# One of four one-hot masks per block moved from VectorE to ScalarE in the last stage of a graph network kernel

### What is the reference?

```
ei = emb[atom_z[src]];  ej = emb[atom_z[dst]]
gate = silu(edge_attr @ W1.T + b1) @ W2.T + b2 + sum(ei * (ej @ adaptW.T), -1)
msg = gate * h[dst] * (cw * node_mult[dst])
agg = segment_sum(msg, src) / clip(segment_sum(node_mult[dst], src), 1e-8)
x = x + layernorm(h + agg) * gamma + beta
```

### What was edited?

The fourth high one-hot of a block is no longer made by VectorE's comparison. ScalarE makes it in two passes of 784 elements, in the same buffer: first the absolute difference of the row of numbers and the node's high part, then `relu(1 - difference)`, which is 1 where they are equal and 0 elsewhere. The first pass for block b + 1 stands between the two passes of `high_part` for block b, the second one behind them. The scatter waits for both engines' one-hots. One semaphore is replaced by another of the same use in a branch that isn't taken, to make room.

```diff
@@ message (VectorE)
-                one_hot(b, par, 2)
+                one_hot(b, par, 2).then_inc(s["l_oh"], 1)
                 dve.wait_ge(s["dve_step"], n0 + 2)
                 v.tensor_tensor(lm[:, par, :, :], lg[:, par, :, :], bc(la[:, par, :].unsqueeze(2), [P, 4, C]), ALU.add).then_inc(s["dve_step"], 1)
-                one_hot(b, par, 3).then_inc(s["l_oh"], 1)
                 dve.wait_ge(s["dve_step"], n0 + 3)
@@ ScalarE
+            def apart(b, par):
+                act.wait_ge(s["l_mm"], b + 1)
+                a.activation(ohn[:, par, 3, :], iota_b, ACT.Abs, scale=-1.0, bias=lsrc[:, bass.ds(b * 4 + 3, 1)]).then_inc(s["l_apart"], 1)
+
+            def last_one_hot(b, par):
+                act.wait_ge(s["l_apart"], b + 1)
+                a.activation(ohn[:, par, 3, :], ohn[:, par, 3, :], ACT.Relu, scale=-1.0, bias=1.0).then_inc(s["l_last_oh"], 1)
+
-            def high_part(b, par):
+            def high_part(b, par, after=True):
                 act.wait_ge(s["l_msg"], b + LB + 1)
                 a.activation(hl[:, par, :, :].rearrange("p k (g h f) -> p (k g) h f", h=2, f=FW)[:, :, 0, :],
                              lm[:, par, :, :].rearrange("p k (g f) -> p (k g) f", f=FW), ACT.Copy, scale=1.0 / LOW).then_inc(s["l_hi"], 1)
+                if after:
+                    apart(b + 1, (par + 1) % LB)
                 act.wait_ge(s["l_lo"], b + 1)
                 act.wait_ge(s["l_sc"], b + 1)
                 a.activation(hl2[:, par, :, :, :], bc(hl[:, par, :, :].unsqueeze(3), [P, 4, C2P, 2]), ACT.Copy).then_inc(s["l_twin"], 1)
+            act.wait_ge(s["consts"], 6)
+            act.wait_ge(s["mask_ready"], 1)
+            apart(0, 0)
+            last_one_hot(0, 0)
-            with act.Fori(0, NB // LB) as i:
+            with act.Fori(0, NB // LB - 1) as i:
                 for par in range(LB):
                     high_part(i * LB + par, par)
+                    last_one_hot(i * LB + (par + 1), (par + 1) % LB)
...
@@ scatter (TensorE)
                 pe.wait_ge(s["l_oh"], b + 1)
+                pe.wait_ge(s["l_last_oh"], b + 1)
                 pe.wait_ge(s["l_sc"], b + LB + 1)
```

More of the change, by code:

```diff
@@ L263, in build @@
         merge_new, merge16 = wreg[:, 704:784], wreg[:, 1152:1232]
-        names = """merge_ready third_done third_evac gate_zero in_gate in_small in_edges in_types in_x in_cw tables_tt tables_T t_onehot t_mm t_evac tn_stored
+        names = """l_apart l_last_oh merge_ready third_done third_evac gate_zero in_gate in_small in_edges in_types in_x in_cw tables_tt tables_T t_onehot t_mm t_evac tn_stored
             consts ones_row c0_cmp c0_sum c0_ready keys_prep dve_step pool_step
@@ L269, in build @@
             attr_in0 attr_in1 z_done silu_done gate_done g_evac gstored0 gstored1 cw_ready
-            pool_passed ones_ready deg_mm deg_row deg_tr rows_summed total_mm total_ready all_keys_ready all_onehots0 all_onehots1 all_used0 all_used1 all_step all_step_passed
+            pool_passed ones_ready deg_mm deg_row deg_tr rows_summed total_mm total_ready all_keys_ready all_onehots0 all_onehots1 all_used0 all_used1 all_step
             all_evac all_deg deg_col dinv_stored dinv_in
@@ L763, in _ @@
                     dve.wait_ge(s["all_keys_ready"], w * 3 + 3)
-                    dve.sem_inc(s["all_step_passed"], 1)
+                    dve.sem_inc(s["pool_passed"], 1)
                     with dve.Fori(0, NB // 2) as g:
@@ L1328, in high_part @@
                 a.activation(hl2[:, par, :, :, :], bc(hl[:, par, :, :].unsqueeze(3), [P, 4, C2P, 2]), ACT.Copy).then_inc(s["l_twin"], 1)
-            with act.Fori(0, NB // LB) as i:
+            act.wait_ge(s["consts"], 6)
[3 more added lines that the diff above has]
+            with act.Fori(0, NB // LB - 1) as i:
                 for par in range(LB):
                     high_part(i * LB + par, par)
+                    last_one_hot(i * LB + (par + 1), (par + 1) % LB)
+            for par in range(LB):
+                high_part(NB - LB + par, par, after=(par < LB - 1))
+                if par < LB - 1:
+                    last_one_hot(NB - LB + par + 1, par + 1)
             act.wait_ge(s["l_mm"], NB + LB)
```

### Where does the old version spend its time?

How to read it: one execution, slowest core, us unless ns; L and a number is a source line. 1 busy time by engine, 2 the same in 40 slices (tenths; PEclk the granted TensorE clock), 3 DMA queues, 4 the chain that set the end, 5 groups by cost and what they waited for, 6 DMA issues and landing times.

```text
span 1793.1 us, 29893 instructions
## 1 busy us (share of the span) xinstructions
PE 1459.6 (81%) x8781; PEld 921.9 (51%) x8781; DVE 1135.8 (63%) x3402; ACT 409.3 (23%) x748; POOL 990.5 (55%) x1273
## 2 busy tenths in 40 slices
PE   5999999886998789779698799659777777877775
PEld 3555555464553455367476677525444444444443
DVE  5999999835354355632412643469777777787777
ACT  1444444412111111100101461012222221222220
POOL 0322222577777777777740000277777777777770
PEclk9999999988999899958687889879999999999997
DMA  4122112111111321120000000183333233333330
GB/s 106 60 61 61 56 56 62 52 7 25 30 54 37 101 71 39 27 50 2 4 2 0 1 22 1 33 104 88 79 80 80 79 77 75 82 80 79 82 98 15
DMA packets 127184, 95.12 MB, mean 53 GB/s; under 512 B 54454, under 2 KB 112851, under 8 KB 126995
## 3 DMA queue, kind: packets, MB, share of 16 engines
q1 hardware_dynamic: 97858, 69.58, 14.2%
q0 software_dynamic: 27648, 24.55, 6.9%
q10 hardware_dynamic: 1608, 0.06, 0.1%
HBM read 72.98 MB, written 21.13 MB: 52 GB/s over the span
## 4 chain that ended last, share of the span: by engine, by line
PE 44%; POOL 25%; DVE 12%; issue 10%; DMA 4%; ACT 3%; POOLq 2%; ACTq 0%; SPq 0%; DVEq 0%
POOL adj L578 24%; PE ps L1483 18%; PE ps L1535 6%; DVE H L677 5%; PE ps L1378 3%; PE ps L1384 2%; PE ps L1661 2%; PE ps L1577 2%; PE ps L1509 2%; PE ps L1407 2%; PE ps L1591 2%; ACT adj L1313 1%; DVE H L678 1%; DMA S<-relu 1%; POOLq L522 1%
## 5 line engine op out<-in xcount | busy, mean ns | idle before, releaser
L1680 PE MATMUL ps<-adj 128*128 128x392 f16 x2496 | 451.6, 340 | 120.6 <-DVE adj L1101 120.5
L578 POOL DMA_INDIRECT adj<-hv_nodes,H x416 | 459.4, 1104 | 132.0 <-issue 126.2
L555 POOL DMA_INDIRECT zst<-in_node_type,zix x416 | 416.1, 1000 | 157.7 <-issue 131.3
L1680 PEld LDWEIGHTS ps<-adj 128*128 128x128 f16 x2496 | 242.6, 100 | 301.2 <-DVE adj L1101 120.7
L1483 PE MATMUL ps<-adj,H 128*96 128x384 f16 (+3 forms) x1800 | 321.9, 342 | 48.9 <-ACT H L1250 48.9
L1483 PEld LDWEIGHTS ps<-adj,H 128*96 128x96 f16 (+1 forms) x1800 | 207.0, 116 | 158.2 <-issue 59.7
L677 DVE TENSOR_SCALAR H<-dinv_q,big 128x400 f16<-128x400 f16 x784 | 200.2, 317 | 26.9 <-PE ps L1378 26.5
L1378 PE MATMUL ps<-H 128*128 128x400 f16 x784 | 162.9, 340 | 21.7 <-DVE H L678 20.4
L1095 DVE TENSOR_SCALAR adj<-adj,H 128x784 f16<-128x784 f16 x416 | 177.3, 428 | 0.0
L524 POOL COPY big<-big 128x12 f32 x196 | 31.2, 197 | 223.2 <-DVE H L678 178.3
L1378 PEld LDWEIGHTS ps<-H 128*128 128x128 f16 x784 | 81.1, 116 | 106.3 <-issue 60.2
(11 more groups left out here) (303 smaller groups left out, 1719.9 us busy)
## 6 DMA issues: line engine op xcount, KB each, us to landing
adj<-type_src_rows SPq DMA_DIRECT2D x104, 119.0 KB
adj<-gate_edges SPq DMA_DIRECT2D x104, 96.0 KB
S<-in_edge_attr SPq DMA_DIRECT2D x104, 80.0 KB
zst<-in_node_type,zix POOLq DMA_INDIRECT x416
adj<-hv_nodes,H POOLq DMA_INDIRECT x416, 2.7
S<-relu SPq DMA_DIRECT2D x24, 216.0 KB
gate_edges<-big SPq DMA_DIRECT2D x26, 192.0 KB, 2.2
gate_edges<-S SPq DMA_DIRECT2D x26, 192.0 KB, 2.0
```

The source lines that it names most:

```text
L555: g.indirect_dma_start(out=zst[:, j % 2, k:k + 1], out_offset=None, in_=d["node_type"][:, None], in_offset=bass.IndirectOffsetOnAxis(ap=zi ...
L578: g.indirect_dma_start(out=lh[:, b % LB, k, :], out_offset=None, in_=HV_d, in_offset=bass.IndirectOffsetOnAxis(ap=ldst[:, c:c + 1], axis=0 ...
L1680: ins = mm(ps[:, 2 * g_ + c, 0:SH], mst[:, par, k, 2 * FW * g_:2 * FW * (g_ + 1), :].rearrange("p m a -> p (m a)"), ohn[:, par, k, c * SH: ...
```

### What were the times without the change?

| | |
|---|---|
| median of 3 runs | 1792.76 us |
| profiled execution, its own time | 1794.86 us |
| its span | 1793.1 us |
| mean granted TensorE clock | 0.913 |
| PE busy | 1459.6 us (81%) |
| VectorE (DVE) busy | 1135.8 us (63%) |
| GpSimd (POOL) busy | 990.5 us (55%) |
| ScalarE (ACT) busy | 409.3 us (23%) |

### What was expected?

The prediction took GpSimd's gathers to bound the last stage; about 10 us from earlier products and 5 us from the removed comparison gave 1793 - 15 = 1778 us, range 1750 to 1802 us.

### Faster or slower?

Run time went down by 2.4%.

The changed kernel took 1747.49 us (median of 4 runs, 1745.44 to 1752.30) beside 1791.65 us before: a ratio of 0.9756, 95% interval 0.9731 to 0.9781, so 44 us faster. The execution that was profiled is the slowest of the four, 1752.30 us.

The account below looks back on a forecast made before the run.

Parts of the forecast that it names:

- GpSimd sets the pace and VectorE's comparison is off the path: Last stage, 1350 to 1700 us: gathers busy 275.7 us plus 75.3 us issue, waiting for nobody; VectorE idle 79.0 us.
- the products start about 0.2 us earlier: VectorE's chain per block: without the fourth comparison the second step waits only for the first, so products start 0.2 us earlier.
- ScalarE has room: Last stage: ScalarE can carry two new passes, about 0.86 us each, one in an existing gap of about 1 us.
- each held gather is spared 0.2 us, 10 us in all: Gathers beside the products: products run 0.2 us less into the next gather, in every second block, saving about 10 us.
- about 60 us: Gathers delayed by the products: 0.6 us per block of four gathers over 104 blocks, the most to be won.
- the comparison itself hinders the gather beside it, 5 us: Last stage: some 5 us more saved if VectorE's fourth comparison hindered the gather running beside it.
- The way to the slower side: Last stage: earlier products catch fourth gathers too, 0.9 us each, 36 us over 40 blocks, about 1819 us; slower: chance 0.23.

### Why the time fell by 44 us, and why the forecast was 30 us short

The forecast was 1778 us in a range of 1750 to 1802; the median is 1747.49 us, just below the range.

**The main cause.** GpSimd's four gathers per block set the pace of the last stage, and VectorE's run of four f16 products held up a gather that started among them: 69 of 416 gathers took 1.6 to 1.9 us and not 0.95, which is 52.7 us. In the changed kernel none took over 1.4 us, and from the first gather to the last the stage took 535.6 us in place of 588.2. The idle time between the gathers stayed (132.0 and 131.7 us), so this is the whole of the stage's gain. The profiled executions show 10 us less of it in their spans, because in the changed one the stage began 7.9 us later and the end behind it took 2.2 us longer.

Timeline of the kernel before, one held gather (L1101 is the four products, L578 the gather, L1137 VectorE's step behind the products):

```profile
1511.71 1.15 DVE L1101 TENSOR_TENSOR adj<-adj 128x384 f16<-128x384 f16 x4
...
1512.04 1.91 POOL L578 DMA_INDIRECT adj<-hv_nodes,H  x1 [0.30 <-issue]
...
1512.78 0.35 DVE L1137 SCALAR_TENSOR_TENSOR adj<-adj 128x192 f16<-128x192 f16 x1
```

It ends at 1513.95, 0.82 us after VectorE's step behind the products ended at 1513.13. All 69 held gathers of the kernel before ended 0.82 us after the end of that step. With the change a gather in the same run of products takes 0.94 us, or at most some 0.2 us more. The Trainium skill, in "SBUF — State Buffer", section "SBUF: two separate sides", says that VectorE and GpSimd share a port pair under an exclusive lock: against a GpSimd operation that reads SBUF (the on-chip memory), a VectorE operation with two SBUF inputs, as these products have, keeps the pair for its whole instruction if it starts first, and GpSimd blocks. The trace agrees that a held gather goes on only at the end of a VectorE step; no run here shows which port it waits for. It differs in one thing: in the kernel before that end is mostly not the next one but, as here, the fourth.

**That GpSimd sets the pace and VectorE's comparison is off the path: right.** GpSimd still waits for nothing but issue. With the fourth comparison left on VectorE, but done while VectorE waits for the gathers, the kernel took 1741.01 us and VectorE was busy for longer than before (1155.4 against 1135.8 us). So the move to ScalarE brought nothing by itself; what helped in both kernels was what its leaving did to VectorE's chain between the gathers' landing and the products.

**That the products start about 0.2 us earlier: right.** From the start of a block's first VectorE step to the start of the products it took 2.70 us (median over the blocks), in place of 2.96.

**That ScalarE has room: right.** The two passes took 932 and 840 ns, estimated at 860 each, and from 1350 to 1650 us nobody waited for them.

**That each held gather is spared 0.2 us, 10 us in all: wrong.** This is the step that failed. It took the hold to last until the products are through, before the change and after it, so that an earlier end spares just the shift. It also counted it in every second block, where 69 gathers in 104 blocks were held. But a hold is nearly all or nothing. A gather that came 0.36 us into the products took 1.09 us in the kernel before with one wait added ahead of the products, and one that came at 0.35 us took 1.90 us in the kernel before with two small steps added to VectorE's chain. In the changed kernel every gather passes, at once or at the end of the product in progress, so 52.7 us were spared and not 10. There 88 gathers came 0.8 us into the products and took 0.94 to 1.17 us; by the forecast's picture they would still have stood to the end of the run, as nine did in the changed kernel with one small step added (1.43 to 1.44 us). The forecast's own bound, "about 60 us", was the right size of the term; the trace before gave no reason to believe that all of it could go. That the forecast had the direction right is partly luck: with two small steps added to the changed kernel the products still started 0.14 us earlier than before the change, and the kernel took 1831.88 us, 40 us more than before it.

**That the comparison itself hinders the gather beside it, 5 us: not seen.** With the comparison on VectorE at another place the mean gather was 977 ns, with the change 979 ns.

**The way to the slower side was real.** The forecast put 1819 us on earlier products catching more gathers. Two small VectorE steps of 4 columns in the changed kernel gave 1831.88 us, with 101 gathers over 1.4 us. Of these 39 came at the very start of the products, as the forecast had feared, but took 2.23 to 2.24 us, 1.3 us too long and not 0.9. In the change itself none was held.

**Why the gathers pass: in part open.** Shown by edits is that it hangs on VectorE's chain just ahead of the products: the kernel before with a wait there, and no work moved, took 1755.93 us; the changed kernel with the comparison done for nothing at its old place went back to 1789.62 us. In the changed kernel the step that follows the missing comparison stands 0.04 us behind the end of the step whose result it needs, where before the comparison covered that wait. Nine of the ten traces (before, the change and eight edited kernels) fit the rule that no gather takes over 1.4 us where VectorE's chain has such a gap within the last steps ahead of the products, and most that meet the products are held to the end of the run where it has none (of those that came 0.6 us into the products 6 of 56 passed at the end of the third in the kernel before, and 27 of 68 in the one with the comparison for nothing). The tenth does not: with one small step in the gap the rows show none, and the kernel was still fast (1755.71 us, 9 gathers over 1.4 us). Another rule, read after the runs and tested by none, fits all ten: in the five kernels of 1741 to 1756 us one of the last steps starts at most 0.06 us after the end of the step that it waits for, or VectorE stands idle for it (0.17 us, with the wait added directly ahead of the products); in the five of 1790 to 1837 us every such distance is 0.17 us or more and filled with other work. How the two engines settle who goes first is not shown by these traces.

### What carries over to other kernels?

Where GpSimd's indirect transfers set the pace, look in the timeline for transfers that take longer than the others of their kind, and for what VectorE runs beside them: their excess over the undisturbed ones, summed, is what there is to win, and an engine with idle time can be the one that causes it. Work that can be done while VectorE waits for data anyway belongs there and not in its chain; that alone gave 1741.01 us here, with no second engine. An edit that shifts the chain of such a pair of engines by some 0.1 us can move the time by far more than itself, here by about 40 us either way, so measure it.

### What was not expected of the hardware?

- A wait that makes VectorE's products start later (0.17 us idle ahead of them) made the kernel 38 us faster than before, and 0.1 to 0.2 us more work on an engine with idle time made it 37 to 42 us slower.
- Every one of the 429 gathers over 1.4 us in the ten traces ended 0.81 to 0.83 us after the end of VectorE's step behind the products; an undisturbed one takes 0.94 us in all.
- In the changed kernel GpSimd also wins against VectorE: the four products take 1.20 us beside a gather that passes at once, and 1.16 us in the few blocks in which the gather waits for the end of the fourth and takes 1.15 to 1.17 us.
